# Cross-attention with gate on Trainium2: the context and the projection weight stored as one tensor, its first chunk split by partitions

**Profile.** How to read it: one execution, slowest core, us unless ns; L and a number is a source line. 1 busy time by engine, 2 the same in 40 slices (tenths; PEclk the granted TensorE clock), 3 DMA queues, 4 the chain that set the end, 5 groups by cost and what they waited for, 6 DMA issues and landing times.

```text
span 153.6 us, 1726 instructions; the slowest of 8 cores (149.7 to 153.6 us)
## 1 busy us (share of the span) xinstructions
PE 137.0 (89%) x684; PEld 116.5 (76%) x684; DVE 105.7 (69%) x115; ACT 73.6 (48%) x101; POOL 6.2 (4%) x19
## 2 busy tenths in 40 slices
PE   0099999999999999999999999999999999999600
PEld 0077888888998898888888888888888888888600
DVE  0185835349946773699357899952887995899671
ACT  3154731389809443505684861802974013443640
POOL 1000000000000000000000000000000000042060
PEclk9999999999999999999999999999999999999965
DMA  4899999999993000000000000000693000006115
GB/s 69 250 275 340 352 340 313 356 274 285 335 339 166 0 0 2 0 4 2 0 0 0 0 0 4 0 0 0 181 379 123 4 0 0 0 0 223 50 68 205
DMA packets 4759, 18.97 MB, mean 124 GB/s; under 512 B 528, under 2 KB 656, under 8 KB 3728
## 3 DMA queue, kind: packets, MB, share of 16 engines
q1 hardware_dynamic: 4464, 18.29, 36.5%
q10 hardware_dynamic: 288, 0.59, 1.4%
HBM read 16.78 MB, written 2.10 MB: 123 GB/s over the span
## 4 chain that ended last, share of the span: by engine, by line
PE 80%; DVE 6%; DMA 4%; ACT 3%; issue 1%; POOL 1%; POOLq 1%; DVEq 0%
PE psum L665 75%; PE psum L720 5%; DMA wt_raw<-in_wt 4%; DVE row L569 2%; DVE P L563 2%; ACT P L392 1%; ACT P L387 1%; DVE row L574 1%; POOLq L43 1%; PE psum L750 1%; POOL stat L248 1%; ACT G L392 0%; DVE G L563 0%; DVE P L583 0%; DVEq L43 0%
## 5 line engine op out<-in xcount | busy, mean ns | idle before, releaser
L665 PE MATMUL psum<-g_h,a_h 128*128 128x512 f32 x64 | 25.3, 395 | 0.0
L665 PE MATMUL psum<-g_h,a_l 128*128 128x512 f32 x64 | 25.0, 390 | 0.0
L665 PE MATMUL psum<-g_l,a_h 128*128 128x512 f32 x64 | 24.9, 389 | 0.0
L665 PE MATMUL psum<-wt_h,ct_h 128*128 128x512 f32 x32 | 13.1, 453 | 7.6 <-DVE wt_h L434 7.6
L665 PEld LDWEIGHTS psum<-g_h,a_l 128*128 128x128 f32 x64 | 12.0, 188 | 2.6
L665 PEld LDWEIGHTS psum<-wt_h,ct_h 128*128 128x128 f32 x32 | 7.0, 222 | 9.1 <-ACT ct_h L260 7.5
L665 PEld LDWEIGHTS psum<-g_h,a_h 128*128 128x128 f32 x64 | 12.0, 188 | 2.4
L665 PEld LDWEIGHTS psum<-g_l,a_h 128*128 128x128 f32 x64 | 12.0, 188 | 2.3
L665 PE MATMUL psum<-wt_h,ct_l 128*128 128x512 f32 x32 | 12.5, 432 | 0.0
L260 ACT ACTIVATE T_h<-T_raw 128x2048 fp32r<-128x2048 f32 x4 | 7.6, 1921 | 10.2 <-PE psum L665 10.2
L429 DVE TENSOR_TENSOR g_l<-g_raw,g_h 128x2048 fp32r<-128x2048 f32 x4 | 9.1, 2287 | 4.3 <-ACT g_h L260 4.3
(11 more groups left out here) (109 smaller groups left out, 299.0 us busy)
## 6 DMA issues: line engine op xcount, KB each, us to landing
g_raw<-in_g SPq DMA_DIRECT2D x4, 1024.0 KB, 20.0
B_raw<-in_g SPq DMA_DIRECT2D x3, 1024.0 KB, 10.4
a_raw<-in_xt SPq DMA_DIRECT2D x4, 512.0 KB, 15.2
row<-in_x SPq DMA_DIRECT2D x4, 512.0 KB, 6.8
wt_raw<-in_wt SPq DMA_DIRECT2D x3, 512.0 KB, 10.1
ct_raw<-in_ct SPq DMA_DIRECT2D x4, 256.0 KB, 7.3
T_raw<-in_g SPq DMA_DIRECT2D x1, 1024.0 KB, 13.8
out<-row SPq DMA_DIRECT2D x2, 512.0 KB, 3.0
```

The lines of the kernel that those rows point to most:

```text
L665: return nc.tensor.matmul(tile, a, m, start=start, stop=stop, skip_group_check=True)
```

**Starting point.**

- time, median of 3 runs: 155.52 us (155.25 to 173.69)
- profiled execution's own time: 155.31 us
- its span, slowest core: 153.6 us (cores 149.7 to 153.6)
- TensorE busy: 137.0 us, 89%
- VectorE, ScalarE, GpSimd busy: 105.7, 73.6, 6.2 us
- TensorE's share of the chain that ended last: 80%
- DMA share of that chain: 4%, the load of the weight's first half
- wt_raw loads, 512 KB each: 3, median 10.1 us from issue to landing
- ct_raw loads, 256 KB each: 4, median 7.3 us from issue to landing

**Computes.**

```
mp   = ctx @ W_mem.T                          # 256 x 1024
attn = softmax(x @ mp.T / sqrt(1024))
mem  = attn @ mp
gate = sigmoid(concat(x, mem) @ W_gate.T + b_gate)
out  = rmsnorm(x + gate * mem) * norm_w
```

**Change tried.** The host stores ctx and W_mem, both transposed, side by side: one tensor of 4 chunks x 128 partitions x 1536 floats, so a row of a chunk is 6 KB (2 KB of ctx, 4 KB of the weight). In SBUF the two lie side by side in the same way and are used through slices. Chunks 1 to 3 are one transfer each instead of two. Chunk 0 is two transfers in place of three: partitions 0 to 63 on SyncE's queue, 64 to 127 on ScalarE's, 384 KB each; ScalarE's first copy and VectorE's first one wait for both.

```diff
--- before.py
+++ after.py
@@ -27,7 +27,7 @@
 CHUNK = 2
 
 
-def build(nc, xt, x, ct, wt, g1, g2, b_gate, norm_w, out):
+def build(nc, xt, x, cw, g1, g2, b_gate, norm_w, out):
 
 
 
@@ -59,8 +59,10 @@
         g1_raw, g1_l, g1_h = zip(*[cut_at(f"g1{h}{q}", QUAD, 32 * h + 8 * q, 32 * h + 16 + 8 * q)
                                    for h in range(2) for q in range(2)])
         a_raw, a_l, a_h = zip(*[cut_at(f"a{q}", [PART, 4, N], 64 + 4 * q, 80 + 4 * q) for q in range(4)])
-        wt_raw, wt_l, wt_h = cut_at("wt", [PART, KE, D], 96, 112)
-        ct_raw, ct_l, ct_h = cut_at("ct", [PART, KE, ROWS], 128, 136)
+
+        cw_raw, cw_l, cw_h = cut_at("cw", [PART, KE, ROWS + D], 96, 120)
+        ct_raw, ct_l, ct_h = (t[:, :, 0:ROWS] for t in (cw_raw, cw_l, cw_h))
+        wt_raw, wt_l, wt_h = (t[:, :, ROWS:ROWS + D] for t in (cw_raw, cw_l, cw_h))
         mp_raw, mp_l, mp_h = cut_at("mp", [PART, NT, D], 144, 160)
 
         BLOCK_B, BLOCK_A, PAIR = [PART, 4, BANK], [PART, 4, N], [PART, NB, BANK]
@@ -150,8 +152,7 @@
         MEM_BANK = [[0, 2, 3, 7], [1, 0, 2, 3]]
         MEMT_BANK = [[0, 2, 3, 7], [1, 0, 2, 3]]
 
-        ct_in, wt_in = [sem(f"ct{k}_in") for k in range(KE)], [sem(f"wt{k}_in") for k in range(KE)]
-        wt0_in = [sem(f"wt0_{h}_in") for h in range(2)]
+        cw_in = [sem(f"cw{k}_in") for k in range(KE)]
         a_in = [sem(f"a{q}_in") for q in range(4)]
         g1_in, g2_in = [sem(f"g1{i}_in") for i in range(4)], [sem(f"g2{i}_in") for i in range(4)]
         row_in = [sem(f"row{n}_in") for n in range(NT)]
@@ -188,11 +189,9 @@
 
         @block.sync
         def _(sp):
-            sp.dma_start(ct_raw[:, 0, :], ct[0]).then_inc(ct_in[0], DMA)
-            sp.dma_start(wt_raw[:, 0, HALF[1]], wt[0, :, HALF[1]]).then_inc(wt0_in[1], DMA)
+            sp.dma_start(cw_raw[0:64, 0, :], cw[0, 0:64, :]).then_inc(cw_in[0], DMA)
             for k in range(1, KE):
-                sp.dma_start(ct_raw[:, k, :], ct[k]).then_inc(ct_in[k], DMA)
-                sp.dma_start(wt_raw[:, k, :], wt[k]).then_inc(wt_in[k], DMA)
+                sp.dma_start(cw_raw[:, k, :], cw[k]).then_inc(cw_in[k], DMA)
             for q in range(2):
                 sp.dma_start(a_raw[q][:, :, :], xt[q]).then_inc(a_in[q], DMA)
             for i in range(2):
@@ -259,12 +258,12 @@
             def copy(dst, src):
                 return nc.scalar.activation(dst, src, ACT.Copy)
 
-            act.dma_start(wt_raw[:, 0, HALF[0]], wt[0, :, HALF[0]]).then_inc(wt0_in[0], DMA)
+            act.dma_start(cw_raw[64:PART, 0, :], cw[0, 64:PART, :]).then_inc(cw_in[0], DMA)
             for k in range(KE):
-                act.wait_ge(ct_in[k], DMA)
+
+                act.wait_ge(cw_in[k], 2 * DMA if k == 0 else DMA)
                 copy(ct_h[:, k, :], ct_raw[:, k, :]).then_inc(ct_high, 1)
                 if k >= 1:
-                    act.wait_ge(wt_in[k], DMA)
                     copy(wt_h[:, k, :], wt_raw[:, k, :]).then_inc(wt_high, 1)
 
             def a_cut(q):
@@ -429,8 +428,8 @@
                 return nc.vector.tensor_tensor(dst, src, high.bitcast(F32), ALU.subtract)
 
             nc.vector.memset(ones[:, :], 1.0).then_inc(ones_done, 1)
+            dve.wait_ge(cw_in[0], 2 * DMA)
             for h in range(2):
-                dve.wait_ge(wt0_in[h], DMA)
                 nc.vector.tensor_copy(wt_h[:, 0, HALF[h]], wt_raw[:, 0, HALF[h]]).then_inc(wt0_high, 1)
             for k in range(KE):
                 dve.wait_ge(ct_high, k + 1)
@@ -842,7 +841,6 @@
     w, g = np.asarray(inputs["L0_xattn_W_mem"]), np.asarray(inputs["L0_xattn_W_gate"])
     gt = g.T
     shared = {
-        "wt": np.ascontiguousarray(w.T.reshape(KE, PART, D)),
         "g1": np.stack([by_part(gt[BANK * k:BANK * k + BANK, BANK * h:BANK * h + BANK])
                         for h in range(2) for k in range(2)]),
         "g2": np.stack([by_part(gt[D + BANK * k:D + BANK * k + BANK, BANK * h:BANK * h + BANK])
@@ -856,11 +854,12 @@
         laid = {"xt": np.stack([by_part(xc[N * b:N * b + N, BANK * k:BANK * k + BANK].T)
                                 for b in range(B) for k in range(2)]),
                 "x": np.ascontiguousarray(xc.reshape(NT, PART, D)),
-                "ct": np.ascontiguousarray(cc.T.reshape(KE, PART, ROWS)), **shared}
+                "cw": np.ascontiguousarray(np.concatenate([cc.T.reshape(KE, PART, ROWS), w.T.reshape(KE, PART, D)],
+                                                          axis=2)), **shared}
         maps.append({f"in_{name}": a for name, a in laid.items()})
     nc = bacc.Bacc("TRN2", target_bir_lowering=False, num_devices=1)
     args = [nc.dram_tensor(f"in_{name}", laid[name].shape, mybir.dt.from_np(laid[name].dtype), kind="ExternalInput").ap()
-            for name in ("xt", "x", "ct", "wt", "g1", "g2", "b_gate", "norm_w")]
+            for name in ("xt", "x", "cw", "g1", "g2", "b_gate", "norm_w")]
     args.append(nc.dram_tensor("out_0", (PART, NT, D), F32, kind="ExternalOutput").ap())
     build(nc, *args)
     results = run_bass_kernel_spmd(nc, maps, core_ids=list(range(CORES))).results
```

**Estimate beforehand.** TensorE, which waits for no transfer once started, was taken to bound the kernel. A start 0.8 us later, less about 0.4 us taken back, gave 155.5 + 0.3 to 0.5; the forecast was 155.9 us, range 154.2 to 157.5 us.

**After the run.** Run time went up by 0.85%.

The changed kernel takes 156.65 us (median of 9 runs, 155.79 to 156.78) and the kernel before, on the same chips, 155.41 us. The ratio is 1.0085, 95% interval 1.0061 to 1.0108: about 1.3 us slower. Disturbed executions of 171 us and more (one of the nine of the kernel before, 173.69 us) are in none of the ratios and mean spans of this document. The profiled execution took 156.11 us; its slowest core is core 0.

A forecast was written before the change was run, and what follows sets the result against it.

The forecast's parts named there:

- TensorE's start sets the time: TensorE bounds the kernel, waits for no transfer once started, and its start (7.57 us on core 6) hangs on chunk 0.
- Faster arrival of chunks 1 to 3 gains nothing, as there are 4 us of slack: Chunk 1's low part is ready at 12.04 us, while TensorE is busy with chunk 0 until 16.10 us.
- The whole wait and ScalarE's copy behind it cost 0.8 us: Start needs all 768 KB, then ScalarE's 0.63 us ctx copy: TensorE begins at about 8.4 us on core 6, 0.8 us later.
- 0.4 us taken back for larger packets and two evenly filled queues: Chunk 0's transfers: an estimated gain of about 0.4 us, set against the 0.8 us later start.
- Only half of a delay may be paid, if TensorE's pace rises at an unmoved moment: First eight matmuls take 3.75 us, later eight 1.98 us; more than half is paid if that moment moves beyond the start.
- The way to the other side, rows of 6 KB that save time on the late cores: Saving half of the late cores' 2.5 us in first transfers starts TensorE about 0.8 us earlier net: 154.5 us.

**Why the prediction was right in its direction and missed the sizes.**

The main cause of the loss is the split of the first chunk (768 KB, one of four of the contraction, called chunk 0) into partitions 0 to 63 and 64 to 127. With two such halves the kernel took 156.59 us. With two halves by columns over all 128 partitions, the same bytes on each queue and the same wait for everything, it took 155.44 us, and with three pieces by columns 155.17 us: 1.2 to 1.4 us of loss. The second cause is that wait. With three pieces waited for one by one the kernel took 154.27 us, so the wait for the whole chunk costs 0.9 us by the medians; by the ratios to the kernel before (0.9967 and 1.0006) it is 0.6 us. Against both stands what the packed tensor gains by itself: 0.8 us by the medians (155.03 to 154.27 us), 0.5 us by the ratio.

- **TensorE's start sets the time: right on the mean, too coarse for the slowest core.** TensorE waits once, at the start, and the span behind its first matmul is 145.4 us on average before and after. But the mean start rose by 1.6 us, the latest by 0.6 us (8.38 to 8.94 us) and the time by 1.3 us. From core to core the 24 matmuls of the first chunk took 6.9 to 8.4 us, as TensorE's pace rose sooner or later, and that decides with the start which core ends last.
- **Faster arrival of chunks 1 to 3 gains nothing, as there are 4 us of slack: right for the change, incomplete for the packing.** In the changed kernel TensorE never waits for them: the low part of chunk 1 was ready at 13.07 us, with TensorE busy with chunk 0 until 16.7 us. But with everything packed and chunk 0 in three pieces with their own waits, as before the change, the kernel gained 0.5 to 0.8 us. The slowest core's span fell from 153.16 to 152.47 us while the fastest one's rose from 150.00 to 150.71 us. TensorE started at 6.42 us at the latest there and not at 8.38 us, and one core, started at 5.42 us, waited 0.7 us for chunk 1: the slack is gone where the start is early. How the packing evens out the cores, by the chunks behind or by the longer rows from which chunk 0 is read, wasn't tried.
- **The whole wait and ScalarE's copy behind it cost 0.8 us: right.** The copy of 0.63 us now starts with the last byte (8.04 us on core 0) and TensorE follows at 8.72 us. Measured by itself the wait costs 0.6 to 0.9 us. The 0.8 us were worked out on core 6, which started at 7.57 us; core 3, which started last at 8.38 us, wasn't read.
- **0.4 us taken back for larger packets and two evenly filled queues: this is the step that failed.** The term had no row behind it, and its sign was wrong: the packed rows gave 0.5 to 0.8 us and the split cost 1.4 us, so +0.6 to +0.9 us stand where -0.4 us was put. The queues were filled evenly but not served evenly. From 4 to 5 us on core 6, ScalarE's half had 101% of the 16 DMA engines and SyncE's queue nearly nothing, at 233 GB/s (246 GB/s on core 4), where a single transfer of the whole chunk, on one queue, moved 344 GB/s. The Trainium skill, "SBUF — State Buffer", section "Door 1: The DMA port swizzle", gives a reason: partitions 0 to 63 reach 8 of the 16 ports by which transfers enter SBUF, and 64 to 127 the other 8, with about 218 GB/s at most for 0 to 63. The traces come near it, 7 to 13% above (233 and 246 GB/s with the engines full); no run here looks at the ports themselves. Its section "Can I just issue two DMAs to hit both halves?" says that two transfers on the two halves serialize. The trace shows that for the most part: on core 6 ScalarE's half had moved 0.11 of its 0.39 MB when SyncE's was through.
- **Only half of a delay may be paid, if TensorE's pace rises at an unmoved moment: it didn't happen on the mean.** The mean start moved by 1.6 us and the mean span behind it by less than 0.1 us, so the delay was paid in full. The moment itself differs from core to core, as the 6.9 to 8.4 us for the first chunk show. The granted clock over the whole span is 0.975 to 0.987 on all cores before and after.
- **The way to the other side, rows of 6 KB that save time on the late cores: real, but outweighed.** It is the 0.5 to 0.8 us of the packed tensor. Its sum was off by 0.2 us: half of 2.5 us less the 0.4 us of the forecast is 0.8 us, and 155.5 - 0.8 is 154.7 us, not 154.5 us. With one transfer for chunk 0 the last core started at 7.42 us against 8.38 before, and even with the wait for the whole chunk the kernel took 155.10 us, a ratio of 1.0016 (0.9988 to 1.0044).

The forecast of 0.3 to 0.5 us was a third of the measured 1.3 us. The range of 154.2 to 157.5 us held the result because it was several times as wide as the forecast change, and not because the terms were right: that is luck.

**What to carry to other kernels.**

Split an urgent load by columns, in transfers of 128 partitions each, and not into partition halves: here the two partition halves (156.59 us) were slower than two column halves (155.44 us) and than one transfer of everything (155.10 us). Give the first compute the smallest piece it can start on, with a wait of its own (154.27 against 155.17 us). And when several cores load at the same time, read the starts of all of them: a change of the load can move the mean, the latest start and the slowest core by different amounts. That one core's later chunks cost or help another core's first is likely from the spread of the starts, but no run here shows it.

**What the runs showed of the hardware that was not expected.**

- Full DMA engines don't mean full rate. 38 packets of 6 KB on 64 partitions took 101.1% of 16 engines for 1 us, or 1.011 x 16 / 38 = 0.43 us each; over 128 partitions 56 such packets took 111.5%, or 0.32 us each.
- Before the change, one core of each of the pairs 0/1, 2/3, 4/5 and 6/7 starts TensorE at 5.1 to 5.3 us and the other at 7.6 to 8.4 us, and the slowest cores (153.6 us) are two late ones. The Trainium skill, "HBM Reference", section "Specifications (TRN2)", says that two cores share the bandwidth of one memory domain. The starts agree with it, but no run here was made with one core of a pair idle.
- Several waits in a row ahead of ScalarE's first activation moved its table load of 1.28 us from 1.2 us to 5.45 us on core 3, behind the transfers, and to 8.63 us on the slowest core. With these waits in the kernel before it took 157.26 us.
- With one packed tensor, rows of 6 KB for the chunks behind the first and the first chunk in three pieces as before, the gap between slowest and fastest core narrowed from 153.16 - 150.00 = 3.16 us to 152.47 - 150.71 = 1.76 us, and the mean stayed (151.62 and 151.51 us).
- TensorE's first eight matmuls take 3.75 us and a later eight 1.98 us, while the granted clock of these microseconds reads 1.00. The second eight took 2.43 us on one core and 3.17 us on another of the same execution. What sets the moment at which the pace rises isn't shown.
